# A language-model tower on one core: a new order of the prologue's bias rows, first turns and second convolution

### What is the reference?

```python
x = emb_table[sequences] * sqrt(128) + positional_encoding      # (32, 512, 128)
x = transpose(x, (0, 2, 1))                                     # channels first
xc = conv1d(pad_left(x, 2), conv_w) + conv_b                    # 128 channels, 3 taps
def softpos(x, spos):                                           # "extension"
    sel = softmax(x, axis=1)
    return concat([x, einsum('bjt,jk->bkt', sel, spos)], axis=1)
h = concat([softpos(x, spos0), softpos(xc, spos1)], axis=1)     # (32, 512, 512)
n = layernorm(h)
q, k, v = split(n @ w_qkv.T + b_qkv, 3)
h = h + (softmax(q @ k.T / sqrt(512)) @ v) @ w_out.T + b_out
w_t = clip(round(w / (mean(abs(w)) + 1e-10)), -1, 1)            # ternary, times the mean
h = h + layernorm(h) @ (w_t * mean(abs(w))).T + b_ffn
```

### Which lines change?

TensorE forms key_row in four parts, one for each block of the contraction, placed between the merges of the key and query weights, in bank 4, and VectorE copies it out early. Behind the merges, batch 0's first three turns of n, each with its column of the query bias, come ahead of batch 1's convolution; the fourth turn follows it. The transpose of batch 1's convolution comes ahead of its first extension, and the row of the values' bias behind both. VectorE and ScalarE are reordered to match, and GpSimd adds the attention bias of batch 0 earlier.

```diff
--- before.py
+++ after.py
@@ -183,6 +183,7 @@
         merged_ready = sem("merged_ready")
         merged_hi = sem("merged_hi")
         merged_split = sem("merged_split")
+        key_row_summed, key_row_ready = sem("key_row_summed"), sem("key_row_ready")
         bias_mm_ready = sem("bias_mm_ready")
         bias_ready = sem("bias_ready")
         abs_ready = sem("abs_ready")
@@ -523,7 +524,7 @@
             def add_attention_bias(f, p):
                 pool.wait_ge(h_ext_ready, 2 * f + 2)
                 if early(f, 1):
-                    pool.wait_ge(bias_ready, 4)
+                    pool.wait_ge(bias_ready, 3)
                 if not early(f, 2):
                     pool.wait_ge(y_stored, 64 * f - 64)
                 for j in range(NT):
@@ -556,6 +557,8 @@
                     sel_rest(e, 0)
                 if TW and not G:
                     sel_rest(g, 1)
+                if QV and not S:
+                    add_attention_bias(f, 1 - p)
                 if S:
                     p_rest(b, 3)
                 if TW and G:
@@ -566,7 +569,7 @@
                     add_attention_bias(f, 1 - p)
                 if more:
                     gather(e + 1)
-                if QV and (G or not S):
+                if QV and G:
                     add_attention_bias(f, 1 - p)
                 if TW:
                     n_rest(g, 0)
@@ -712,16 +715,44 @@
             pe.wait_ge(consts_ready, 3)
             for _ in range(WARM):
                 nc.tensor.matmul(fr[2][:, 0:P], ident[:, :], ident[:, :], start=True, stop=True)
+            def key_row_part(c):
+                last = nc.tensor.matmul(mm[4][:, :], b_wide[:, 0, c, :], w_qkv_sb[:, c, :],
+                                        start=(c == 0), stop=(c == NT - 1))
+                if c == NT - 1:
+                    last.then_inc(key_row_summed, 1)
+
+            def turn_first_n(j):
+                pe.wait_ge(n_ready, j + 1)
+                if j == 0:
+
+                    pe.wait_ge(key_row_ready, 1)
+                    pe.wait_ge(merged_split, NT + 2)
+                if j == 3:
+                    pe.wait_ge(first_nt_split, 1)
+                for c in range(NT):
+                    last = nc.tensor.transpose(mm[FIRST_NT_BANK[j]][:, half(c)], n[:, j, half(c)], ident[:, :])
+                last.then_inc(first_nt_turned, 1)
+
+            def query_bias(j):
+                for c in range(NT):
+                    nc.tensor.matmul(fr[2][:, j:j + 1], w_qkv_sb[:, NT + c, half(j)], b_qkv_sb[:, c:c + 1],
+                                     start=(c == 0), stop=(c == NT - 1))
+
             key_query_merge(0)
             key_query_merge(1)
+            pe.wait_ge(wide_ready, 8)
+            key_row_part(0)
             pe.wait_ge(xe_ready, 1)
             for c in range(NT):
                 last = nc.tensor.transpose(fr[1][:, half(c)], xe[:, c, :], ident[:, :])
             last.then_inc(first_x_turned, 1)
             key_query_merge(2)
+            key_row_part(1)
+            key_row_part(2)
             pe.wait_ge(small_split, 4)
             convolution(0)
             key_query_merge(3, (0, 1))
+            key_row_part(3)
             pe.wait_ge(h_x_ready, 1)
             conv_transpose(0, 0)
             key_query_merge(3, (2, 3))
@@ -736,44 +767,21 @@
             extension(0, 1)
             value_out_merge(2)
             value_out_merge(3)
-            convolution(1)
-
-            def turn_first_n(j):
-                pe.wait_ge(n_ready, j + 1)
-                if j == 0:
-
-                    pe.wait_ge(merged_split, NT + 2)
-                if j == 3:
-                    pe.wait_ge(first_nt_split, 1)
-                for c in range(NT):
-                    last = nc.tensor.transpose(mm[FIRST_NT_BANK[j]][:, half(c)], n[:, j, half(c)], ident[:, :])
-                last.then_inc(first_nt_turned, 1)
-
-            def query_bias(j):
-                for c in range(NT):
-                    nc.tensor.matmul(fr[2][:, j:j + 1], w_qkv_sb[:, NT + c, half(j)], b_qkv_sb[:, c:c + 1],
-                                     start=(c == 0), stop=(c == NT - 1))
-
-            pe.wait_ge(wide_ready, 8)
             turn_first_n(0)
             query_bias(0)
             turn_first_n(1)
             query_bias(1)
             turn_first_n(2)
             query_bias(2)
+            convolution(1)
             turn_first_n(3)
             query_bias(3)
             for c in range(NT):
                 last = nc.tensor.matmul(fr[2][:, NT:NT + 1], b_wide[:, 0, c, :], b_qkv_sb[:, c:c + 1],
                                         start=(c == 0), stop=(c == NT - 1))
             last.then_inc(bias_mm_ready, 1)
+            conv_transpose(1, 1)
             extension(1, 0)
-            conv_transpose(1, 1)
-            pe.wait_ge(merged_split, 2 * NT)
-            for c in range(NT):
-                last = nc.tensor.matmul(mm[2][:, :], b_wide[:, 0, c, :], w_qkv_sb[:, c, :],
-                                        start=(c == 0), stop=(c == NT - 1))
-            last.then_inc(bias_mm_ready, 1)
             pe.wait_ge(bias_ready, 2)
             for c in range(NT):
                 last = nc.tensor.matmul(fr[2][:, :], b_wide[:, 1, c, :], w_out_sb[:, c, :],
@@ -784,7 +792,6 @@
             queries(0, 0, 1)
             queries(0, 0, 2)
             pe.wait_ge(abs_ready, 1)
-            pe.wait_ge(bias_ready, 3)
             nc.tensor.matmul(mm[2][:, 0:1], ones[:, :], wsum[:, :], start=True, stop=True).then_inc(abs_total, 1)
             extension(1, 1)
             queries(0, 0, 3)
@@ -1035,25 +1042,31 @@
                                  ).then_inc(first_sel_high, 1)
             merged_half(vo_hi, 0, NT)
             store_ext(0, 0, 1)
+            merged_half(vo_hi, 1, NT)
+            ln1_guess(0)
             store_x(1, 1)
             channel_exp(1, 0)
-            ln1_guess(0)
-            merged_half(vo_hi, 1, NT)
             for j in range(NT):
                 ln1_normalise(0, 0, j)
-            pair_half(1)
             merged_half(vo_hi, 2, NT)
-            merged_half(vo_hi, 3, NT)
-            sel_half(1, 0)
-            conv_side(1)
-            for j in range(NT):
+
+            def first_nt_half(j):
                 act.wait_ge(first_nt_turned, j + 1)
                 nc.scalar.activation(nt_hi[0][:, :, half(j)],
                                      mm[FIRST_NT_BANK[j]][:, :].rearrange("p (c k) -> p c k", c=NT), ACT.Copy
                                      ).then_inc(first_nt_high, 1)
+
+            first_nt_half(0)
+            pair_half(1)
+            first_nt_half(1)
+            merged_half(vo_hi, 3, NT)
+            sel_half(1, 0)
+            first_nt_half(2)
+            conv_side(1)
+            first_nt_half(3)
+            channel_exp(1, 1)
             store_ext(1, 1, 0)
             channel_exp(2, 0)
-            channel_exp(1, 1)
             act.wait_ge(bias_ready, 2)
             sel_half(1, 1)
             sel_half(2, 0)
@@ -1412,45 +1425,52 @@
                                     op=ALU.subtract).then_inc(first_sel_split, 1)
             merged_rest(vo_lo, vo_hi, 0, NT)
             channel_shift(1, 0)
+            dve.wait_ge(key_row_summed, 1)
+            nc.vector.tensor_copy(key_row[:, :], mm[4][:, :]).then_inc(key_row_ready, 1)
             dve.wait_ge(h_ext_ready, 2)
             ln1_stats(0, CEXT_BLK)
             ln1_finish_stats(0)
             ln1_scale(0)
             form_pairs(1, 1)
             merged_rest(vo_lo, vo_hi, 1, NT)
-            pair_rest(1)
             channel_softmax(1, 0)
-            dve.wait_ge(ffn_loaded, 32)
-            nc.vector.tensor_reduce(wsum[:, :], w_ffn_sb[:, :, :].rearrange("p c t -> p (c t)"), AX_X, ALU.add,
-                                    apply_absolute_value=True).then_inc(abs_ready, 1)
             merged_rest(vo_lo, vo_hi, 2, NT)
-            merged_rest(vo_lo, vo_hi, 3, NT)
-            for j in range(NT):
+
+            def first_nt_rest(j):
                 dve.wait_ge(first_nt_high, j + 1)
                 nc.vector.tensor_tensor(out=nt_lo[0][:, :, half(j)],
                                         in0=mm[FIRST_NT_BANK[j]][:, :].rearrange("p (c k) -> p c k", c=NT),
                                         in1=nt_hi[0][:, :, half(j)], op=ALU.subtract).then_inc(first_nt_split, 1)
+
+            first_nt_rest(0)
+            pair_rest(1)
+            first_nt_rest(1)
+            merged_rest(vo_lo, vo_hi, 3, NT)
+            first_nt_rest(2)
+            dve.wait_ge(ffn_loaded, 32)
+            nc.vector.tensor_reduce(wsum[:, :], w_ffn_sb[:, :, :].rearrange("p c t -> p (c t)"), AX_X, ALU.add,
+                                    apply_absolute_value=True).then_inc(abs_ready, 1)
             join_conv(1, 1)
+            first_nt_rest(3)
             dve.wait_ge(bias_mm_ready, 1)
             nc.vector.tensor_copy(q_bias[:, :], fr[2][:, 0:NT]).then_inc(bias_ready, 1)
             nc.vector.tensor_copy(bqbk[:, :], fr[2][:, NT:NT + 1]).then_inc(bias_ready, 1)
```

(21 more changed lines are left out.)

### What does the profiler show before the change?

The page is one execution under the profiler, slowest core; times in us unless marked ns, Lnnn a source line. Parts: engine busy times, 40 slices in busy tenths (PEclk is TensorE's granted clock), DMA queues, the critical chain, the costliest instruction groups (busy, mean ns, idle before and its releaser), DMA issues.

```text
span 1703.5 us, 29357 instructions
## 1 busy us (share of the span) xinstructions
PE 1687.9 (99%) x7918; PEld 791.0 (46%) x7918; DVE 1349.0 (79%) x3138; ACT 931.0 (55%) x1805; POOL 963.8 (57%) x869
## 2 busy tenths in 40 slices
PE   8999999999999999999999999999999999999999
PEld 4644444444444444444444444444444444444444
DVE  6788878788887878878788877888878788887755
ACT  3355555655565655565655565655565555565533
POOL 3265656565656564656565656665656655654434
PEclk9799999999999999999999999999999999999999
DMA  5145455555455555455555445555445545554434
GB/s 189 38 88 131 97 120 126 121 120 133 92 125 120 121 123 127 103 114 126 120 121 130 96 123 120 121 123 127 112 106 125 120 118 130 113 108 117 92 83 109
DMA packets 551841, 197.04 MB, mean 116 GB/s; under 512 B 491456, under 2 KB 522688, under 8 KB 551744
## 3 DMA queue, kind: packets, MB, share of 16 engines
q1 hardware_dynamic: 547648, 187.71, 47.5%
q0 software_dynamic: 4096, 8.40, 2.0%
HBM read 30.55 MB, written 49.28 MB: 47 GB/s over the span
## 4 chain that ended last, share of the span: by engine, by line
PE 91%; DVE 3%; ACT 2%; issue 1%; SPq 1%; DMA 1%; POOL 0%; DVEq 0%; ACTq 0%
PE mm L612 24%; PE mm L611 24%; PE mm L610 24%; PE mm L691 6%; PE mm L692 6%; PE fr L626 1%; PE fr L628 1%; PE fr L627 1%; PE fr L645 1%; PE fr L646 1%; PE fr L647 1%; DVE junk L1292 0%; PE fr L754 0%; DMA gathered_sb<-in_emb,idx 0%; ACT w_sb L977 0%
## 5 line engine op out<-in xcount | busy, mean ns | idle before, releaser
L513 POOL TENSOR_TENSOR w_sb<-w_sb 128x512 f16<-128x512 f32 x128 | 156.7, 1224 | 274.8 <-ACT w_sb L1006 272.9
L520 POOL TENSOR_TENSOR n_lo<-w_sb,n_hi 128x512 f16<-128x512 f32 x128 | 148.5, 1160 | 157.5 <-ACT n_hi L984 157.2
L999 ACT ACTIVATE w_sb<-mm,s_bias 128x512 f32<-128x512 f32 x128 | 87.7, 685 | 236.8 <-DVE s_bias L1317 236.8
L988 ACT ACTIVATE q_hi<-mm,q_bias 128x512 f16<-128x512 f32 x128 | 87.7, 687 | 224.7 <-PE mm L612 224.7
L610 PE MATMUL mm<-v_hi,pt_hi 128*128 128x512 f16 x512 | 194.1, 379 | 1.7 <-DMA pt_lo<-w_sb 1.7
L611 PE MATMUL mm<-nt_lo,m_hi 128*128 128x512 f16 x512 | 194.0, 379 | 0.0
L612 PE MATMUL mm<-nt_hi,m_lo 128*128 128x512 f16 x512 | 194.0, 379 | 0.0
L610 PE MATMUL mm<-vo_hi,nt_hi 128*128 128x512 f16 x512 | 194.0, 379 | 0.0
L611 PE MATMUL mm<-vo_lo,nt_hi 128*128 128x512 f16 x512 | 194.0, 379 | 0.0
L612 PE MATMUL mm<-vo_hi,nt_lo 128*128 128x512 f16 x512 | 194.0, 379 | 0.0
L610 PE MATMUL mm<-nt_hi,q_hi 128*128 128x512 f16 x512 | 194.0, 379 | 0.0
(11 more groups left out here) (161 smaller groups left out, 3506.5 us busy)
## 6 DMA issues: line engine op xcount, KB each, us to landing
out_h<-res SPq DMA_DIRECT2D x64, 256.0 KB, 2.5
out_h<-w_sb SPq DMA_DIRECT2D x64, 256.0 KB, 2.7
x_turn<-x_blk SPq DMA_DIRECT2D x31, 256.0 KB, 2.3
x_t<-x_turn SPq DMA_DIRECT2D x124, 64.0 KB, 2.3
conv_turn<-conv_blk SPq DMA_DIRECT2D x29, 256.0 KB, 2.2
conv_t<-conv_turn SPq DMA_DIRECT2D x116, 64.0 KB, 2.0
w_sb<-in_w_qkv SPq DMA_DIRECT2D x8, 256.0 KB, 3.9
gathered_sb<-in_emb,idx POOLq DMA_INDIRECT x128
```

The costliest lines, as they stand in the source:

```text
L513: nc.gpsimd.tensor_tensor(out=p_lo[:, j, :], in0=prob[:, j, :], in1=p_hi[:, j, :], op=ALU.subtract).then_inc(p_split, 1)
L520: nc.gpsimd.tensor_tensor(out=n2_lo[:, j, :], in0=n2[:, j, :], in1=n2_hi[:, j, :], op=ALU.subtract).then_inc(n2_split, 1)
L988: nc.scalar.activation(q_hi[:, j, :], mm[QUERY_BANK[j]][:, :], ACT.Identity, bias=q_bias[:, j:j + 1]).then_inc(q_high, 1)
L999: nc.scalar.activation(prob[:, j, :], mm[SCORE_BANK[j]][:, :], ACT.Exp, bias=s_bias[:, j:j + 1], scale=SCALE, accum_out=p_sum[:, j:j + 1]) ...
```

### How long did it take before?

| what | value |
|---|---|
| time, median of 3 runs | 1704.12 us (1701.08 to 1706.31) |
| profiled execution, its own time | 1705.53 us |
| span of the profiled execution | 1703.5 us |
| mean granted TensorE clock | 0.995 |
| TensorE busy | 1687.9 us, 99% |
| VectorE busy | 1349.0 us, 79% |
| ScalarE busy | 931.0 us, 55% |
| GpSimd busy | 963.8 us, 57% |

### What happened to the run time?

New time over old: 0.9963, so close to no change.

| | before | after |
|---|---|---|
| time, median of 7 runs each | 1704.04 us (1701.06 to 1708.02) | 1696.28 us (1694.69 to 1696.91) |
| ratio after to before | | 0.9963, 95% interval 0.9951 to 0.9976 |
| span of the traced execution | 1703.5 us | 1694.2 us |
| mean granted clock of the traced execution | 0.995 | 0.999 |

The kernel became faster, by 7.8 us in the medians and by 0.37% (6.3 us) in the ratio.

The account below looks back on a forecast made before the run. TensorE, busy 99% of the span, was taken to bound the kernel. A gross gain of 13.9 us, less 1.8 for a new wait and 3 given back, made about 9 us net: 1695 us, range 1689 to 1702.

Parts of the forecast that it names:

- The wait of 2.4 us goes: End of the prologue, ahead of batch 1's convolution: three turns of n fill TensorE's wait, saving 2.4 us.
- The clock stays up, and 7.5 us go: Behind that wait: TensorE's clock stays up, so of 15 us left at half clock 7.5 us go.
- the one-column products holding the clock at half: Between the turns: these products keep half clock, 7.5 of the 9 us are not gained, time about 1702.5 us.
- The key row leaves the stretch, 4.4 us less 0.4 us: Half-clock stretch: the key row's 4.4 us leave; its quarters go before waits among the merges, about 0.4 us spilling over.
- A new wait of 1.8 us ahead of the transpose: Transpose of batch 1's convolution: VectorE's sum over the weights ahead of the join opens a wait of about 1.8 us.
- Another 3 us given back: Behind the prologue: VectorE, 90% busy, and GpSimd's earlier bias additions should give back another 3 us.

Follow-up runs that it names:

- the first experiments: Four edits on one chip: before with wait filled (0.9999) or key row alone changed (0.9996); after with convolution first (0.9993) or bias additions put back (0.9965).

### Why the prediction of 1695 us was close, and which of its terms were off

**The main cause is the new order.** The first three turns of n (transposes on TensorE) do the work that TensorE had ready while the pairs for batch 1's convolution were not. With the order alone changed (TensorE's list, and those of the other engines to match), and the row of the keys' bias (the key row) at its old place, the kernel took 0.9968 of the time of before (interval 0.9956 to 0.9979), 5.4 us less; the whole change took 0.9963, 6.3 us less. With the convolution put back ahead of the turns in the changed kernel, and the key row still in front, it took 0.9993 (0.9982 to 1.0003), and the gain was gone. Not all of that last step need lie in the prologue: in its one trace 2.7 us were lost by the first attention and 3.6 us behind it, in longer steps of the loop. The traces of before and after have one such step each, so the lead of 8.6 us that they show at the first attention, and still at the last batch's convolution, was made in the prologue.

What the order saves is a wait of 2.1 to 2.4 us and time at half clock: over the runs, (1 - clock) times the span was 6.4 to 7.1 us before, 3.0 us with the order alone and 2.4 us with the whole change. How the gain divides between the two is not settled. That a low clock costs time is seen among runs of one kernel: of before, 6 runs at a mean clock of 0.994 or 0.995 had a median 4.5 us above that of 13 runs at 0.997 or 0.998. But filling the wait with two products that nobody reads gave 2.0 us (0.9993 to 0.9981, with overlapping intervals) in the changed kernel with the convolution put back ahead, and nothing (0.9999, 0.9990 to 1.0008) in the kernel before.

**"The wait of 2.4 us goes": held.** In the trace after, the first turn starts as the last merge ends, and the convolution follows the third turn with no wait.

**"The clock stays up, and 7.5 us go": the direction held, the size did not.** The clock still fell, at about 51.5 us, and stayed at half until about 55 us: 1.7 us lost where the traced execution of before lost 8.5 us. That execution had a mean clock of 0.995; of 29 runs of before beside the first experiments, 23 were at 0.996 or higher. Over all of them the loss was 6.4 us, and 2.4 us were left after, so the change takes about 4.0 us from it. The term was nearly twice too large for two reasons: the cost was read from one trace, which lost 2.1 us more than the runs on average, and the clock did not stay up. The mean clocks of the 29 runs of that one kernel went from 0.994 to 0.998. The Trainium skill says on the page "TensorE: Matmul & The Clock Gate", section "What's actually happening", that the point at which the clock rises behind a kernel's start differs from run to run of one kernel. The spread measured here comes from the end of the prologue, not from the start: up to 40 us the granted clock was 1.00 in every trace.

**The way in which it could have come to no gain, the one-column products holding the clock at half: a true mechanism with too high a price.** With the wait of before filled by two idle products, the clock stayed at full until about 50.6 us and then fell, after 4.6 us of turns and one-column products; with the convolution put back ahead of the turns it fell at about 50.3 us, after 5.1 us of them without a single wait. There TensorE was shown busy for 2.00 of 2.00 us as the clock fell. In the changed kernel the convolution, twelve products of 256 columns in 1.3 us, stands between the third and the fourth turn; the clock fell only after the fourth turn, the last one-column products and the wait of 1.40 us. It rose again within the values' row, so that it was at half for some 3.5 us and not for the whole stretch. Whether the convolution in the middle keeps the clock up was not tried by itself. The time of 1702.5 us that was given for this way did not come about.

**"The key row leaves the stretch, 4.4 us less 0.4 us": the work left, but alone it was worth nothing that could be measured.** Moved alone, with the old order kept, the kernel took 0.9996 (0.9985 to 1.0006). It had been the first long product behind the slow stretch, at 4.41 us from start to start, and it was the work in which the clock came back; without it the clock came back in the next one, the values' row, which took 5.28 instead of 3.60 us. Over the runs the loss to the clock rose from 6.4 to 7.8 us; that the moved row is the reason is not shown, and in its trace three longer steps of the loop took back another 1.5 us against before. In the new order, the row in front brings the first queries 3.4 us closer to the first turn (15.1 against 18.5 us). What that is worth in time lies between 0.9 us (by the two ratios, whose intervals overlap) and 3.5 us (by the medians). The cost in front, forecast at 0.4 us, was 0.15 us.

**"A new wait of 1.8 us ahead of the transpose": held, at 1.40 us.** VectorE's sum over the weights (2.27 us, from 47.25 us) does stand just ahead of the join that it waits for (49.44 us). In the list of before it stood ahead of that join as well, but ran from 45.94 us, when the join (56.30 us) was still far off.

**"Another 3 us given back": the place was right, the size was 2.2 us.** The lead was 10.9 us at the first queries and 8.6 us at the first attention, and stayed so to the last batch's convolution. The cause seen in the trace is that GpSimd's bias additions run beside VectorE's row terms (dot products of n with the key row), three of which take about 1.5 instead of 0.75 us, so that the first values wait 1.25 us and the second 0.56 us. With the additions put back behind the gather of later rows both waits vanished, and yet the time was the same, 0.9965 against 0.9963: 1.4 us of waits came up at batch 2's convolution, its transpose and its extension. The give-back is thus not bound to one place; that the chain through VectorE, ScalarE and DMA behind the prologue sets it is likely, but no run shows it. The Trainium skill says on the page "SBUF — State Buffer", section "Who interferes with whom", that a VectorE instruction with two SBUF inputs contends with a GpSimd instruction that reads SBUF; the row terms read n and the key row, and their 0.75 us alone and 1.45 to 1.73 us beside GpSimd's additions and subtractions agree.

The sum for the traced executions, from the end of the merges to the first attention: 2.4 (wait) + 6.8 (clock, 8.5 - 1.7) + 3.4 (key row at full clock, start to start as the values' row of before) - 1.4 - 1.25 - 0.56 = 9.4 us, against 8.8 us measured (73.6 us before, 64.8 us after); 0.6 us are not accounted for. The forecast of 9 us net was met within 1.3 us in the medians (7.8 us; 6.3 us by the ratio) in part by luck: two gains that were too large, the clock and the key row, stood against two losses that were too large as well, the wait and the give-back.

### What carries over to other kernels?

Where an engine waits for one product in its list, put ready work of a later item into the wait, and follow it through the other engines' lists; here this was most of the gain. Price a slow clock over many runs and not from one trace, look whether the work behind it was waiting anyway, and ask of dense work that is moved away whether it was the work that brought the clock back. When a wait is removed behind a prologue, look for the next wait of the same chain before counting it.

### What was not expected of the hardware?

- TensorE's clock fell to half in a stretch in which the engine showed no wait, only turns and one-column products (at about 50.3 us with the convolution put back ahead of the turns; TensorE busy 2.00 of 2.00 us in the stretches before and during the fall).
- A wait of about 2 us ahead of such a stretch went with two outcomes in one kernel: 5 of 12 runs at a mean clock of 0.994 and 5 at 0.998. With the wait filled by two float32 products of 512 columns, none of 12 was at 0.994 or 0.995.
- Half clock can be free. In four of the eight traces the clock fell once more around the first attention, where TensorE had waited 1.7 to 1.8 us, and 1.7 us were lost there; a later wait of about 1.5 us vanished in the same traces, and the time from the first attention to the last batch's convolution, less single longer steps, was 1448.9 to 1449.1 us with and without it.
- In the loop, single steps take 0.5 to 0.9 us more than 50.95 us when a turned selection comes late: one step in the traced execution of before and of after, none with the bias additions put back, 3 each with the key row alone and the order alone, 4 with the convolution first and its wait filled, 5 with the wait of before filled, 6 with the convolution first. These are single executions; whether an edit in the prologue changes how often it happens stays open.
